# A four-layer attention and expert kernel: the far tile goes first through layer 0's attention

**Profile.** How to read it: one execution, slowest core, us unless ns; L and a number is a source line. 1 busy time by engine, 2 the same in 40 slices (tenths; PEclk the granted TensorE clock), 3 DMA queues, 4 the chain that set the end, 5 groups by cost and what they waited for, 6 DMA issues and landing times.

```text
span 172.3 us, 3784 instructions; the slowest of 8 cores (169.4 to 172.3 us)
## 1 busy us (share of the span) xinstructions
PE 161.9 (94%) x1332; PEld 130.7 (76%) x1332; DVE 124.3 (72%) x464; ACT 88.9 (52%) x241; POOL 60.1 (35%) x105
## 2 busy tenths in 40 slices
PE   6699999899899999999999999999999898999994
PEld 6576697678687876556668898879988796776994
DVE  6537787437987796977656997779568799845782
ACT  2056844344315553047637676339136774777581
POOL 8600359518940599012001000220425624401340
PEclk9969999999999999999999999999999999999999
DMA  5899991000000000000000000000000000000001
GB/s 66 213 348 336 352 259 45 0 4 0 0 0 6 0 0 4 0 0 0 4 0 0 4 2 0 15 4 15 1 6 0 0 2 0 4 0 4 0 4 30
DMA packets 2962, 7.43 MB, mean 43 GB/s; under 512 B 368, under 2 KB 1664, under 8 KB 2816
## 3 DMA queue, kind: packets, MB, share of 16 engines
q1 hardware_dynamic: 2768, 7.12, 13.9%
q10 hardware_dynamic: 176, 0.07, 0.3%
HBM read 6.93 MB, written 0.13 MB: 41 GB/s over the span
## 4 chain that ended last, share of the span: by engine, by line
PE 70%; DVE 13%; ACT 5%; POOL 4%; issue 3%; DMA 3%; POOLq 1%; SPq 0%; DVEq 0%
PE act_bank L406 35%; PE dve_bank L406 25%; PE act_bank L410 8%; PE dve_bank L410 3%; DMA X<-in_x 3%; DVE CV L1880 2%; POOL lg L1438 2%; POOL rstd L1364 1%; DVE stats L1556 1%; DVE za L1893 1%; DVE XN L1577 1%; DVE X L1650 1%; DVE mv L1561 1%; ACT XT L1038 1%; ACT QS L1038 1%
## 5 line engine op out<-in xcount | busy, mean ns | idle before, releaser
L406 PE MATMUL act_bank<-ones_row 128*128 128x128 f32 x304 | 41.5, 287 | 1.4 <-POOL mv L1453 1.4
L1364 POOL TENSOR_TENSOR rstd<-mv,mhalf 128x1 f32<-128x1 f32 (+2 forms) x21 | 13.2, 630 | 79.9 <-DVE mv L1561 79.9
L406 PEld LDWEIGHTS act_bank<-ones_row 128*128 128x128 f32 x304 | 38.6, 201 | 1.8 <-POOL mv L1453 1.4
L406 PE MATMUL act_bank<-XT,pack_l 128*128 128x144 f32 (+4 forms) x92 | 19.1, 330 | 1.2 <-ACT XT L1038 1.2
L1062 ACT ACTIVATE probs_or_hidden<-act_bank 128x144 f32<-128x144 f32 (+1 forms) x32 | 10.4, 337 | 14.9 <-PE act_bank L406 14.6
L1125 ACT ACTIVATE probs_or_hidden<-act_bank 128x512 f32<-128x512 f32 (+4 forms) x36 | 15.0, 474 | 5.8 <-PE act_bank L406 5.6
L1784 DVE TENSOR_REDUCE QN<-dve_bank 128x3 f32<-128x462 f32 (+1 forms) x30 | 15.6, 573 | 1.9 <-PE dve_bank L406 1.8
L1650 DVE SCALAR_TENSOR_TENSOR X<-dve_bank,GATE,X 128x128 f32<-128x128 f32 x40 | 13.2, 347 | 3.7 <-PE dve_bank L406 2.9
L406 PEld LDWEIGHTS act_bank<-XT,pack_l 128*128 128x128 f32 (+1 forms) x92 | 13.2, 187 | 3.4 <-ACT XT L1038 1.8
L406 PE MATMUL dve_bank<-pack_l,probs_or_hidden 128*128 128x128 f32 (+1 forms) x128 | 14.9, 280 | 0.2 <-ACT KS L1038 0.2
L1038 ACT ACTIVATE XT<-act_bank 128x128 f32<-128x128 f32 (+2 forms) x14 | 4.2, 303 | 18.9 <-PE act_bank L410 18.8
(11 more groups left out here) (301 smaller groups left out, 348.9 us busy)
## 6 DMA issues: line engine op xcount, KB each, us to landing
pack_l<-in_l SPq DMA_DIRECT2D x2, 768.0 KB, 11.4
pack_l2f<-in_l2f SPq DMA_DIRECT2D x1, 1024.0 KB, 18.3
pack_l<-in_l SPq DMA_DIRECT2D x1, 648.0 KB, 14.0
pack_l<-in_l SPq DMA_DIRECT2D x1, 640.0 KB, 19.2
pack_l<-in_l SPq DMA_DIRECT2D x1, 532.5 KB, 8.6
pack_l1f<-in_l1f SPq DMA_DIRECT2D x1, 512.0 KB, 7.4
rows<-in_rows SPq DMA_DIRECT2D x1, 460.0 KB, 12.7
pack_l<-in_l SPq DMA_DIRECT2D x1, 392.0 KB, 9.0
```

The lines of the kernel that those rows point to most:

```text
L406: return pe.matmul(o, lhs, rhs, start=start, stop=stop, **k)
L1364: pool.tensor_tensor(rstd[:, n, 0:k], mv[:, n, 0:k, 1], mhalf[:, 0:k], ALU.pow).then_inc(norm_rstd, 1)
```

**Timings so far.**

| | before |
|---|---|
| median of 3 runs | 173.46 us |
| lowest and highest | 172.84, 175.44 us |
| the profiled execution, time | 174.13 us |
| the profiled execution, span of the slowest core | 172.3 us |
| TensorE products, busy | 161.9 us (94%) |
| VectorE, busy | 124.3 us (72%) |
| ScalarE, busy | 88.9 us (52%) |
| GpSimd, busy | 60.1 us (35%) |
| chain that ended last, on TensorE | 70% |

**Reference program.**

```python
# layer 0: x is (4, 512, 128), ctx is (4, 154, 128)
h = layernorm(x)
x = x + softmax(h @ ctx.T) @ ctx
h = layernorm(x)
g = gelu(h @ wg1 + bg1) @ wg2            # 8 experts, the best 2 are kept
gates = top2(softmax(g))
x = x + sum_e gates[e] * (gelu(h @ w_in[e]) @ w_out[e])
# layer 1: K = ctx @ W_k.T, V = ctx @ W_v.T; its feed-forward part needs mean(|w1|), mean(|w2|)
# layer 3: K, V = split(ctx @ Wkv); K = K * rsqrt(mean(K*K over 8) + 1e-6) * k_gamma
```

**Change tried.**

- The far tile's X is loaded by itself; the near tile's two halves are loaded on two queues with a semaphore of their own. The context pack is split: its transpose first, the rest later. Layer 1's wk and wv get a pack of their own. The loads are in another order.
- In layer 0's attention the far tile's steps are issued ahead of the near tile's; the near tile's sums (`l0_out`) come after the transposes that begin the far tile's expert part.
- The key and value products of layers 1 and 3 (`kv_products`) go to steps 0 and 1 of the far tile's expert loop. Their VectorE work (`keys1`, `keys3_start`) goes into the gates and into step 1.
- The sums of absolute weights on ScalarE go into steps 0 and 1, their total on TensorE from step 2 to 3.
- The root of layer 3's keys goes from ScalarE (square root, then a reciprocal on VectorE) to GpSimd, as a power in two pieces.
- Clearing of buffers and warm-up products are placed otherwise: 12, 2 and 3 before; 8, 5, 3, 2 and 5 after.

```diff
@@ -87,10 +87,12 @@
 PACKS = dict(
     ident=[("ident", P)],
     consts=[("blk", P), ("ind8", RB), ("tok16", HR), ("tok32", HR), ("rsel", P), ("ind16", H), ("jind", H), ("jrem", H), ("ind4", J), ("desc", NE)],
-    ctx=[("CT", C), ("CT4", J * W), ("CN", D), ("CL", D), ("EM", 2)],
+    ctx=[("CT", C)],
+    ctx_n=[("CT4", J * W), ("CN", D), ("CL", D), ("EM", 2)],
     **{f"l0_{i}": ([("wg1", 32), ("wg2", NE), ("bg1", 1)] if i == 0 else []) + [(f"w_in{i}", (b - a) * HID0), (f"w_out{i}", (b - a) * 2 * D)]
        for i, (a, b) in enumerate(L0_CHUNKS)},
-    l1=[("wk1", D), ("wv1", D), ("wq1", D), ("wp1", D), ("cw", NH * 3), ("cb", NH), ("wk2", D), ("wv2", D)],
+    l1k=[("wk1", D), ("wv1", D)],
+    l1=[("wq1", D), ("wp1", D), ("cw", NH * 3), ("cb", NH), ("wk2", D), ("wv2", D)],
     l1f=[("w1b", FF), ("w2b", FF)],
     l3k=[("wkv3", 2 * D), ("l3v", 4 * NH)],
     l2=[("wq2", D), ("wd2", E8 * D), ("wg", NE), ("b1e", NE), ("b2e", D)],
@@ -279,7 +281,7 @@
 
 
         act_filled, act_free, dve_filled, dve_free = (sem(n) for n in ("act_bank_filled", "act_bank_free", "dve_bank_filled", "dve_bank_free"))
-        loaded = {n: sem(n + "_loaded") for n in [*PACKS, "x", "rows", "masks"]}
+        loaded = {n: sem(n + "_loaded") for n in [*PACKS, "x", "x_near", "rows", "masks"]}
         pool_setup = sem("pool_setup")
         dve_setup = sem("dve_setup")
         consts_bf = sem("consts_bf")
@@ -362,7 +364,7 @@
 
         def wait_loaded(eng, *names):
             for n in names:
-                eng.wait_ge(loaded[n], 48 if n == "x" else 16)
+                eng.wait_ge(loaded[n], 32 if n in ("x", "x_near") else 16)
 
         def in_runs(v):
 
@@ -492,12 +494,14 @@
 
             def weight_sums():
 
-                pe.wait_ge(wsum_ready, 1)
+                pe.wait_ge(wsum_ready, 2)
                 b = open_v("wsum")
                 mm(b[:, 0:2], ones_row[:], wsum[:, 0:2]).then_inc(dve_filled, 1)
 
             def l0_ffn(s, beside):
                 norm_t(1, s)
+                if s == FAR:
+                    l0_out(NEAR)
                 wait_a("XT", 1, s)
                 wait_loaded(pe, "l0_0")
                 b = open_a("GT", s)
@@ -529,7 +533,7 @@
 
             def kv_products(a):
                 wk, wv = (w["wk1"], w["wv1"]) if a == 0 else (w["wkv3"][:, 0:D], w["wkv3"][:, D:2 * D])
-                wait_loaded(pe, "l1" if a == 0 else "l3k")
+                wait_loaded(pe, "l1k" if a == 0 else "l3k")
                 b = open_v("kv", a)
                 mm(b[:, 0:128], CT[:, 0:P], wk)
                 mm(b[:, 128:256], CT[:, 0:P], wv)
@@ -811,9 +815,10 @@
 
 
             def beside_l0_far(e):
-                if e == 2:
+                if e < 2:
+                    kv_products(e)
+                if e == 3:
                     weight_sums()
-                if e == 3:
                     k_transposes(0)
 
             def beside_l0_near(e):
@@ -960,22 +965,22 @@
                 l3_out(1, B)
 
             pe.wait_ge(pool_setup, 1)
-            keep_warm(12)
+            keep_warm(8)
             wait_loaded(pe, "ident")
             norm_t(0, FAR)
+            keep_warm(5)
+            wait_loaded(pe, "ctx")
+            l0_scores(FAR)
+            norm_t(0, NEAR)
+            keep_warm(3)
+            l0_probs_t(FAR)
+            l0_scores(NEAR)
+            wait_loaded(pe, "ctx_n")
+            l0_out(FAR)
             keep_warm(2)
-            norm_t(0, NEAR)
-            wait_loaded(pe, "ctx")
-            for s in range(2):
-                l0_scores(s)
-            kv_products(1)
-            for s in range(2):
-                l0_probs_t(s)
-            for s in range(2):
-                l0_out(s)
-            kv_products(0)
+            l0_probs_t(NEAR)
+            keep_warm(5)
             pe.wait_ge(consts_bf, 1)
-            keep_warm(3)
             l0_ffn(FAR, beside_l0_far)
             l0_ffn(NEAR, beside_l0_near)
             attention1()
@@ -999,12 +1004,12 @@
         def _(sp):
             load = lambda name: sp.dma_start(packs[name][:], t[name]).then_inc(loaded[name], 16)
             sp.dma_start(X[FAR][:, 0, :], t["x"][:, 0, :]).then_inc(loaded["x"], 16)
-            sp.dma_start(X[NEAR][:], t["x"][:, 1:3, :]).then_inc(loaded["x"], 16)
-            for name in ("ctx", "consts", "l3k", "l1f", "l0_0", "l1", "l0_1", "l0_2"):
+            sp.dma_start(X[NEAR][:, 0, :], t["x"][:, 1, :]).then_inc(loaded["x_near"], 16)
+            for name in ("ctx", "ctx_n", "l1k", "consts", "l0_0", "l1f", "l3k", "l0_1", "l0_2"):
                 load(name)
             sp.dma_start(rows_sb[:], t["rows"].rearrange("(o n) -> o n", o=1).broadcast_to([P, NROWS])).then_inc(loaded["rows"], 16)
             sp.dma_start(masks_raw[:], t["masks"]).then_inc(loaded["masks"], 16)
-            for name in ("l2", "l2f", "l3"):
+            for name in ("l1", "l2", "l2f", "l3"):
                 load(name)
 
 
@@ -1022,6 +1027,7 @@
         @block.scalar
         def _(act):
             act.dma_start(X[FAR][0:HR, 1, :], t["x_halo"]).then_inc(loaded["x"], 16)
+            act.dma_start(X[NEAR][:, 1, :], t["x"][:, 2, :]).then_inc(loaded["x_near"], 16)
             act.dma_start(packs["ident"][:], t["ident"]).then_inc(loaded["ident"], 16)
 
             n_a, n_ready = [0], [0]
@@ -1081,12 +1087,10 @@
                             hidden(s * 2 * NE + 2 * (e + 1) + k, COLS[s])
                     beside(e)
 
-            def weight_sums():
+            def weight_sums(k):
 
                 wait_loaded(act, "l1f")
-                for k, name in enumerate(("w1b", "w2b")):
-                    ins = act.activation(PT[1][:, k * FF:(k + 1) * FF], w[name], ACT.Abs, accum_out=wsum[:, k:k + 1])
-                ins.then_inc(wsum_ready, 1)
+                act.activation(CV[NEAR][:, 2 * k:2 * k + 2, :].rearrange("p k c -> p (k c)"), w[("w1b", "w2b")[k]], ACT.Abs, accum_out=wsum[:, k:k + 1]).then_inc(wsum_ready, 1)
 
             def k_transposes(a):
                 drain(("KTC", a), KTC[a][:], first(C))
@@ -1095,10 +1099,6 @@
                 for g0, g1 in ((0, 3), (3, G)):
                     n = (g1 - g0) * C
                     drain(("KS", a, g0), KS[:, g0:g1, :].rearrange("p g c -> p (g c)"), first(n))
-
-            def k3_root():
-                act.wait_ge(kms_ready, 1)
-                act.activation(msk[:], msk[:], ACT.Sqrt).then_inc(krt_ready, 1)
 
             def ready(func):
 
@@ -1310,6 +1310,8 @@
                 l3_relu(1)
 
             def beside_l0_far(e):
+                if e < 2:
+                    weight_sums(e)
                 if e == 3:
                     k_transposes(0)
 
@@ -1319,16 +1321,14 @@
                 if e == 2:
                     queries_back(0, FAR)
 
-            for s in range(2):
-                norm_t(0, s)
-            for s in range(2):
-                l0_exps_of(s)
-            for s in range(2):
-                l0_probs_t(s)
+            norm_t(0, FAR)
+            l0_exps_of(FAR)
+            norm_t(0, NEAR)
+            l0_probs_t(FAR)
+            l0_exps_of(NEAR)
             act.wait_ge(pool_setup, 1)
-            k3_root()
             ready(ACT.Gelu)
-            weight_sums()
+            l0_probs_t(NEAR)
             l0_ffn(FAR, beside_l0_far)
             l0_ffn(NEAR, beside_l0_near)
             ready(ACT.Exp)
@@ -1403,6 +1403,12 @@
                 pool.wait_ge(x_moved, 4 * 16)
                 pool.tensor_tensor(XL[:], XL[:], w["lnb"].rearrange("p (o d) -> p o d", o=1).broadcast_to([P, 2, D]), ALU.add).then_inc(x_shifted, 1)
 
+            def key_roots(piece):
+
+                pool.wait_ge(kms_ready, 1)
+                ms = msk[:, piece * H:(piece + 1) * H]
+                pool.tensor_tensor(ms, ms, mhalf_h[:], ALU.pow).then_inc(krt_ready, 1)
+
             def query_roots():
 
                 ms = msq[:, 1, H:2 * H]
@@ -1460,12 +1466,13 @@
                 for a in (lg[s], gm[s], qa[s]):
                     pool.memset(a[:], 1.0)
             pool.memset(msk[:], 1.0)
-            for a in range(2):
-                for v in (KBL[a], QN[a]):
-                    last = pool.memset(v[:].bitcast(F32) if v is KBL[a] else v[:], 0.0)
+            pool.memset(KBL[0][:].bitcast(F32), 0.0)
+            power(2)
+            pool.memset(KBL[1][:].bitcast(F32), 0.0)
+            for v in QN[:2]:
+                last = pool.memset(v[:], 0.0)
             pool.memset(HPN[:, :, 0:1], 0.0)
             last.then_inc(pool_step, 1)
-            power(2)
             pool.wait_ge(pool_step, 1)
             wait_loaded(pool, "consts")
             pool.wait_ge(dve_setup, 1)
@@ -1478,12 +1485,14 @@
             gate_exps(FAR)
             masks()
             keys_natural(0)
+            key_roots(0)
             power()
             gate_exps(NEAR)
             keys_grouped(0)
             wait_loaded(pool, "rows")
             add_bias(FAR, w["bp1"], 2)
             high_halves(0, FAR)
+            key_roots(1)
             power()
```

(35 more changed lines are left out.)

**Outcome.** New time over old: 1.067, so slower.

| | before | after |
|---|---|---|
| median of 6 runs | 173.48 us | 184.88 us |
| lowest and highest | 172.84, 175.44 us | 184.6, 185.25 us |
| ratio (95% interval) | | 1.067 (1.062 to 1.071) |
| span of the slowest core, profiled execution | 172.3 us | 183.1 us |

The profile's two cores are the slowest of their executions: core 5 before, core 2 after.

The account below looks back on a forecast made before the run. TensorE was taken to set the end up to and inside the far expert loop. An earlier start (2.6 us off), moved products (2.9 back), late gates (up to 0.7 lost) and some tenths gained made 173.2 us, range 170.4 to 175.6.

Parts of the forecast that it names:

- The prediction's sum: Whole kernel: 2.6 us off, 2.9 us back, up to 0.7 us lost, some tenths gained; no change that counts, 173.2 us.
- The first gate product starts 2.6 us sooner: Ahead of the far tile's expert loop: its first gate product comes 2.6 us sooner, worth its full size.
- The first half of the step: Start of layer 0's attention: a smaller, faster load lets the first far scores come about 2.4 us sooner.
- The second half: From far scores to first gate product: the far tile alone takes an estimated 10.5 us, against 10.8 for both tiles.
- The moved products give back 2.9 us: Far expert loop: two sets of key and value products, 1.44 and 1.46 us, cost full size on gapless TensorE.
- The gates come later and may hold TensorE for some 0.7 us once: Far expert loop: VectorE's later gates may stall TensorE through the four-bank ring, some 0.7 us once, partly hidden by GpSimd's exponential.
- the way to slower: Layer 0's attention: TensorE stays at low clock throughout, then late gates stall the loop: 177 us; slower by over 2%, chance 0.08.

**Why the prediction was wrong.**

It expected no change, 173.2 us, with 170.4 to 175.6; measured were 184.88. The core spoken of is the slowest of each profiled execution.

**The main cause of the outcome** is that the key and value products of layers 1 and 3, with VectorE's work on them, went into the far tile's expert loop. This move alone, made in the kernel before (with the key roots on GpSimd and the weight total a step later, as it needs them), took 186.42 us against 173.5. With the products and VectorE's work undone in the changed kernel the loss fell from 6.7% to 3.0%. On the slowest core the loop grew by 12.3 us, from 13.9 to 26.2. Some 4.1 of these are the products themselves (2.4) and TensorE's wait for the late gates (1.74), as a core that kept the full clock and had no wait behind GpSimd took 18.1 us. Another 1.6 are VectorE's wait behind GpSimd, the difference that its removal made at full clock (21.0 against 19.4 us). The remaining 6.5 or so, by subtraction, are the low clock; two cores of one execution that differed in little else took 23.8 and 18.1 us. The prediction's sum counted the products in full, a quarter of all this, 0.7 us for the late gates, and nothing for the other two.

**"The first gate product starts 2.6 us sooner": wrong, and it was the gain that the sum set against the moved work.** The first half of the step held: the far tile's scores began at 6.93 us where they had begun at 9.26 on the slowest core, though on the other cores it was anything from 2.3 us sooner to 0.9 later (the prediction said 2.4 sooner; the rows it names, 4.31 and 2.1 us for the two loads, give 2.2). The second half failed. It put 10.5 us from there to the first gate product, next to 10.8 before for both tiles. But the 10.8 come from a core whose clock was 0.61 from 8 to 12 us; the six cores that kept the full clock took 9.6 us for both tiles. After the change it took 9.9 to 11.7, and on the slowest core TensorE was busy for only 2.30 of 4 us from 8 to 12. With both tiles taken in turn and only the products moved it took 8.5 us on seven cores. So the far tile first, with its loads and warm-up products, made this stretch 1.4 to 3.3 us longer and not shorter. The loop began at 17.8 to 19.2 us on all eight cores: 1.6 us sooner between the slowest cores, but later by 0.3 to 1.8 on the six that had started at 17.3 to 18.5. There was little or no gain to set against the moved work.

**"The moved products give back 2.9 us": right at full clock, if a little high.** The second set took 1.4 us in the loop (26.05 to 27.41), close to the forecast of 1.44 and 1.46. The first took 2.3 (22.42 to 24.76), since it met the low clock.

**"The gates come later and may hold TensorE for some 0.7 us once": right in kind, mis-sized.** VectorE took the logits up at 21.61, after the near tile's normalisation, then waited for the key products, split the keys (24.79 to 27.1) and began the last step of the gates 11.4 us after the first gate product, not 6.9. TensorE waited 1.46 us for them.

**Missed: the wait behind GpSimd.** The prediction asked how long GpSimd's new roots take and whether they find gaps, and not what VectorE would meet. On all eight cores VectorE's scaling of 32 numbers per partition, 0.18 us before, took 3.75 us beside a 4.30 us instruction on GpSimd, and TensorE waited another 1.49 us. With GpSimd's and VectorE's work ordered so that the two did not meet, the scaling took 0.18 us again and the ratio went from 1.067 to 1.053.

**The low clock: named only as the way to slower, with a chance of 0.08, in the wrong place and too small (177 us).** It was expected through the attention, where the slowest core had 1.00 until 18 us. It came at the head of the loop (0.50 from 20 to 24 us), after TensorE had been busy for 2.30 of 4 us (8 to 12), 3.78 of 4 (12 to 16) and 1.40 of 2 (16 to 18), and again inside it (0.50 from 36 to 40), after 2.54 of 4 (28 to 32). With 23 products added in the waits the clock stayed at 1.00 in the loop, which took 21.0 us in place of 26.2 on the same core, although that core started the loop 4.7 us later, for the most part because it ran at a low pace up to 13 us by chance. The Trainium skill, "TensorE: Matmul & The Clock Gate", section "What's actually happening", says that the low clock is the default and activity lifts it; this case agrees in that the added products kept the clock at 1.00.

**What stays open** is the 3% that remain when the products are put back: the far-first attention with its loads. Restoring the order of GpSimd's clears did not recover it (2.8%). Its traces show the gates 8.6 us after the first gate product, and a low pace of TensorE from 7 to 12 us on some cores; neither was tested alone. Open is also why the two parts do not add up: the move alone cost 7.4%, the rest alone 3.0%, and both together 6.7%.

**What to carry to other kernels.**

Work that fills gaps ahead of a stage is not free inside it: ask which engine the stage's buffers wait for, and count the follower's time too (here the waits for VectorE cost some 3 us and the low clock some 6.5, against 2.4 for the products on TensorE). When a small VectorE instruction is moved, look at what GpSimd runs at that moment; a 0.18 us instruction took nearly as long as the 4.30 us one it stood behind. And before a gain is read off the slowest core's trace, compare the same event on the other cores: a delay of 2.5 us that two of eight have is not the stage's.

**What the hardware showed unexpectedly.**

- GpSimd's clear of a buffer, which reads nothing, held VectorE's `tensor_scalar` as well: 2.42 us for two instructions that took 0.60 once the clears came earlier.
- The clock differs by core in one execution of one program: with the changed order on GpSimd core 7 stayed at 1.000 (175.0 us) and core 4 at 0.962 (181.0 us), from loops of 18.1 and 23.8 us. The time of the whole is that of the least lucky core.
- The records of the granted clock can miss an early low stretch: with the warm-up products added, 1.00 is recorded from 8 to 12 us, while five products (ten records) took 2.50 us there against 1.38 on the same core of the changed kernel. Durations decide.
- The clock fell in the loop though TensorE's only wait in the 4 us before was 1.46 us long. On core 7 with the changed order on GpSimd it stayed at 1.00 after a wait of 1.74 us in the same place.
- GpSimd's power on 16 numbers in each partition took 2.91 us, on 2 numbers 0.70.
